# Weights' exponentials two key tiles later in ScalarE's order, and dense pieces between the values of two tiles

### Which function is being tuned?

```python
x = x + attn(layernorm(x))
x = x + ffn(layernorm(x))

def attn(x):                       # centers, inv_var, amplitudes: (heads, 16)
    q, k, v = split(x @ qkv_w.T)
    q_weights = exp(sum((q - centers) ** 2) * inv_var)
    k_weights = exp(sum((k - centers) ** 2) * inv_var)
    logits = einsum('bihs,bjhs,hs->bijh', q_weights, k_weights, amplitudes)
    return einsum('bijh,bjhd->bihd', softmax(logits / temp, axis=2), v) @ out_w.T

def ffn(x):                        # xr, xk: mixes of x with the row before
    return sigmoid(xr @ W_r.T) * (square(relu(xk @ W_k.T)) @ W_v.T)
```

### What does the change do?

ScalarE takes the exponential of the weights after the first exponential of the tick four ticks behind the end of `dist_q`, instead of two. VectorE's two splits, the stores of the parts, and the earliest ticks of the loads that need them each move one tick later. On TensorE, in a gap with the values of two ticks, the dense piece stands between the two ticks' values instead of behind both; gaps with one tick's values stay as they are.

```diff
-        tick = max([tick] + [end(weighed(b, s, i)[0], f"dist_q{s // 2}") + 9 for i in range(NC)])
+        tick = max([tick] + [end(weighed(b, s, i)[0], f"dist_q{s // 2}") + 10 for i in range(NC)])
...
-        tick = max(tick, end(which[0], f"dist_q{which[1]}") + 8)
+        tick = max(tick, end(which[0], f"dist_q{which[1]}") + 9)
...
-                for task, half in DIST_AT.get(tick - 6, ()):
+                for task, half in DIST_AT.get(tick - 7, ()):
                     store_parts(task[1], task[2], half, PARTS_BEFORE[task, half])
...
-                for tick in values_in(gap):
+
+                ticks = values_in(gap)
+                for tick in ticks[:1]:
                     values(tick)
                 for task, name, part in PIECES_AT.get(name_of(gap), ()):
                     if task[0] == "ffn":
                         ffn_piece(task, name, part)
                     else:
                         prep_piece(task, name, part)
+                for tick in ticks[1:]:
+                    values(tick)
...
                 if tick < TICKS:
                     exponentials(2 * tick)
-                for task, half in DIST_AT.get(tick - 2, ()):
+                for task, half in DIST_AT.get(tick - 4, ()):
                     act.wait_ge(step_free, STEP_NO[task, f"dist_q{half}"] + 1)
                     act.activation(weight[:, :, :], weight[:, :, :], ACT.Exp, scale=inv_var[:, half:half + 1]).then_inc(weighted, 1)
...
-                for task, half in DIST_AT.get(tick - 4, ()):
+                for task, half in DIST_AT.get(tick - 5, ()):
                     late_split(task, half, 0)
-                for task, half in DIST_AT.get(tick - 5, ()):
+                for task, half in DIST_AT.get(tick - 6, ()):
                     late_split(task, half, 1)
```

### Where does the old version spend its time?

The page is one execution under the profiler, slowest core; times in us unless marked ns, Lnnn a source line. Parts: engine busy times, 40 slices in busy tenths (PEclk is TensorE's granted clock), DMA queues, the critical chain, the costliest instruction groups (busy, mean ns, idle before and its releaser), DMA issues.

```text
span 2421.7 us, 47370 instructions
## 1 busy us (share of the span) xinstructions
PE 2246.1 (93%) x20782; PEld 934.3 (39%) x20782; DVE 892.4 (37%) x1761; ACT 2011.8 (83%) x2160; POOL 95.6 (4%) x91
## 2 busy tenths in 40 slices
PE   5889998999999999999999999989999999999997
PEld 3333333333334343343443433434333333333334
DVE  4233333234353343433333342443423423423425
ACT  2678888888888898888888888888889999998882
POOL 0000000000000000000000000000000000000000
PEclk9899999999999999999999999999999999999998
DMA  4622315115051421414223141411413031310110
GB/s 132 168 72 80 81 52 123 47 51 125 25 123 45 91 68 43 92 43 92 69 61 78 39 120 45 90 43 45 107 45 69 28 78 31 62 45 17 45 40 24
DMA packets 154834, 165.67 MB, mean 68 GB/s; under 512 B 79248, under 2 KB 105232, under 8 KB 151728
## 3 DMA queue, kind: packets, MB, share of 16 engines
q1 hardware_dynamic: 152512, 162.31, 26.6%
q10 hardware_dynamic: 2096, 0.14, 0.1%
HBM read 86.45 MB, written 75.89 MB: 67 GB/s over the span
## 4 chain that ended last, share of the span: by engine, by line
PE 78%; ACT 12%; DVE 5%; DMA 1%; issue 1%; SPq 1%; ACTq 0%; DVEq 0%
PE ps_pv L681 37%; PE ps_scores L664 21%; PE ps_step L709 18%; ACT probs L982 11%; ACT weight L1042 1%; PE ps_scores L699 1%; DVE weight L1199 1%; PE ps_scores L694 1%; DVE den_all L1397 1%; DVE o_raw L1288 1%; SPq L498 1%; DMA q_parts<-parts 0%; DMA mu<-mu_k 0%; DVE mixed_r L1271 0%; DMA v_kept<-v_rows 0%
## 5 line engine op out<-in xcount | busy, mean ns | idle before, releaser
L982 ACT ACTIVATE probs<-ps_scores 128x1024 f32<-128x1024 f32 x2048 | 1937.5, 1028 | 261.7 <-PE ps_scores L664 260.5
L681 PE MATMUL ps_pv<-probs,vals 128*32 128x512 f32 x8192 | 1070.9, 624 | 22.4 <-DVE o_raw L1288 16.9
L664 PE MATMUL ps_scores<-q_aug,k_aug 49*128 49x512 f32 x4096 | 715.4, 441 | 102.8 <-ACT probs L982 87.0
L664 PEld LDWEIGHTS ps_scores<-q_aug,k_aug 49*128 49x128 f32 x4096 | 339.6, 187 | 535.0 <-ACT probs L982 313.7
L681 PEld LDWEIGHTS ps_pv<-probs,vals 128*32 128x32 f32 x8192 | 254.7, 144 | 449.0 <-issue 373.7
L1397 DVE RECIPROCAL den_all<-den_all 128x512 f32<-128x512 f32 x63 | 210.8, 3347 | 0.6
L1288 DVE COPY o_raw<-ps_pv 128x512 f32<-128x512 f32 x64 | 44.2, 691 | 253.6 <-PE ps_pv L681 253.6
L1199 DVE TENSOR_SCALAR weight<-ps_step,cen_sq 128x512 f32<-128x512 f32 x57 | 42.8, 751 | 238.1 <-PE ps_step L709 238.1
L1221 DVE COPY qk<-ps_step 128x512 f32<-128x512 f32 x56 | 38.7, 692 | 218.4 <-PE ps_step L709 218.4
L1095 POOL TENSOR_TENSOR qk_sq<-qk 128x512 f32<-128x512 f32 x56 | 62.1, 1108 | 1177.7 <-DVE qk L1221 1177.7
L709 PE MATMUL ps_step<-h_t,wqkv 128*32 128x256 f32 x1600 | 107.9, 387 | 0.0
(11 more groups left out here) (200 smaller groups left out, 1117.2 us busy)
## 6 DMA issues: line engine op xcount, KB each, us to landing
q_aug<-q_parts SPq DMA_DIRECT2D x128, 192.0 KB
k_aug<-k_parts SPq DMA_DIRECT2D x30, 768.0 KB, 10.8
k_parts<-parts SPq DMA_DIRECT2D x32, 512.0 KB, 2.8
q_parts<-parts SPq DMA_DIRECT2D x32, 512.0 KB, 3.8
x_ffn<-x SPq DMA_DIRECT2D x18, 512.0 KB, 4.0
v_kept<-v_rows SPq DMA_DIRECT2D x64, 128.0 KB, 2.5
k_parts<-parts SPq DMA_DIRECT2D x32, 256.0 KB, 3.1
q_parts<-parts SPq DMA_DIRECT2D x32, 256.0 KB, 3.8
```

Of the source, the lines that this page charges most:

```text
L664: mm = pe.matmul(ps_scores[:, g % RING, e, :], k_aug[rows, s % 2, pair, kt * P:(kt + 1) * P], q_aug[rows, u % 2, pair, :], start=True, sto ...
L681: mm = pe.matmul(ps_pv[32 * c:32 * c + 32, :], vals[:, s % 2, kt, :, c], probs[:, tick % PROB_SLOTS, c, :], start=(kt == 0), stop=(kt == K ...
L982: act.activation(probs[:, tick % PROB_SLOTS, 2 * pair:2 * pair + 2, :], ps_scores[:, g % RING, :, :], ACT.Exp).then_inc(probs_ready, 1)
```

### How fast was the old version?

| | before |
|---|---|
| time, median of 3 runs (range) | 2422.94 us (2421.9 to 2438.01) |
| profiled execution: time / span | 2423.54 us / 2421.7 us |
| TensorE busy | 2246.1 us (93%) |
| ScalarE busy | 2011.8 us (83%) |
| VectorE busy | 892.4 us (37%) |
| mean granted clock of TensorE | 0.976 |

### What happened to the run time?

Change in run time: -3.3%.

The changed kernel takes 2347.26 us (median of 4 runs, 2345.83 to 2350.51) against 2425.65 us of the kernel before, run beside it (median of 4, 2421.9 to 2438.01). The ratio is 0.967, with a 95% interval of 0.9633 to 0.9707; by the medians the kernel is 78 us faster. The forecast was 2380 us, within 2366 to 2402.

The account below looks back on a forecast made before the run. TensorE was taken as busiest, tied to ScalarE by the ring of three score banks. 2423 - 42 (ScalarE's wait) - 3 (dense pieces) + 2 (later loads and splits, earlier bank requests) = 2380 us, range 2366 to 2402 us.

Parts of the forecast that it names:

- ScalarE's wait goes, its work stays: Before the 28 weights' exponentials, ScalarE's idle 46.0 us (1.64 us each) goes; its 1.15 us of work each stays.
- What TensorE stood in an event before: 2.30 us: At the weights' exponential at 1735 us, TensorE's next score waited 2.30 us because the exponential behind it came late.
- What of ScalarE's work still reaches TensorE: An undisturbed gap leaves ScalarE 0.35 us idle, so about 0.80 us of its 1.15 us still delays TensorE.
- What a stand of TensorE costs: In the 28 events, savings counted only TensorE's waiting, 2.30 - 0.80 = 1.50 us each, 42 us; no busy-time term.
- Dense pieces between the values save 3 us: In gaps joining two units, a 0.61 us dense piece hides part of TensorE's 12.4 us eviction waits: 3 us, estimated.
- things that come one tile later or ask for their bank earlier give back 2 us: Loads and splits one tile later, and pieces asking for their bank earlier, may cost 2 us.
- The way to the other side: VectorE stands at its split ahead of evictions, TensorE waits for its bank: 2.1 us in 28 events, 59 us; 2440 us.

### Why was the prediction wrong in its size?

The change makes the kernel 78 us faster (2425.65 to 2347.26 us) because ScalarE no longer waits, 1.64 us in the mean of 28 events, for distances that TensorE and VectorE have yet to finish. That wait held up a scores' exponential, and TensorE stood 2.30 us for it in 27 of the events; in 16 of these events its clock fell to half, and the matmuls behind the stand ran slower. With TensorE's order put back, so that the dense pieces stood behind the values again, the kernel took 2346.91 us; with only the dense pieces moved it stayed at 2419.84 us beside 2423.24 us of before. The forecast had ScalarE's wait as the cause and the direction right, and the size too small: 2380 us, 43 us faster, with a range from 2366 us.

- **ScalarE's wait goes, its work stays.** Right: 46.0 us of idle time in 28 events became 0.0, and the work of 1.15 us is still there.
- **What TensorE stood in an event before: 2.30 us.** Right: 27 of the 28 events have one wait of 2.30 us, 62.2 us in all.
- **What of ScalarE's work still reaches TensorE: 0.80 us for each event, so 1.50 us saved in each, 42 us in all.** The direction was right, the 0.80 us too large. The waits within 6.5 us of a weights' exponential add up to 13.7 us after the change, 0.49 us for each of 28 events. So the waits in the events fell by 48.5 us; all of TensorE's waits for the scores' exponentials in this stretch fell by 50.1 us (71.0 to 20.9).
- **What a stand of TensorE costs: its idle time and nothing else.** This was the step that failed. The forecast took it for granted that TensorE works at the same speed before and after, and had no term for its busy time. TensorE's busy time fell by 18.8 us with the same matmuls (2246.1 to 2227.3 us). The granted clock tells why: with 16 of the 27 long stands before it fell to 1.2 GHz, and 16 matmuls that take 1.95 us took up to 3.65 us; after the change it fell in 4 of 27 events. The mean clock before, 0.976, stood in the table, and no term was made of it. The event in which the forecast read its 2.30 us was one of those without a drop. What shows it to be the stands is a run with the whole change and 1.38 us of useless work of ScalarE ahead of each weights' exponential: the kernel took 2404.87 us, the clock was back at 0.976, and of 57.6 us lost, 27.8 us were TensorE's waits and 27.6 us its busy time.
- **Dense pieces between the values save 3 us, and things that come one tile later or ask for their bank earlier give back 2 us.** Both too small to be measured in the time. When only the pieces were moved, the waits for the eviction of the sums fell from 12.4 to 7.2 us and the waits at the dense pieces grew from 4.0 to 6.5 us, but the ratio was 0.999 (0.9969 to 1.0011).
- **The way to the other side: VectorE stands at its split, which moved by one tile only while the exponential moved by two.** It did not come: the trace after shows no wait of VectorE's split for any of the 28 exponentials of the main loop. Its price of 2.1 us an event was worked out from no row.

With the two terms at their measured size, 50 us of waits and 19 us of busy time, the sum is 69 of the 76.0 us by which the profiled executions differ. Most of the rest lies behind the last event: from its distances to the end the kernel took 687.3 us before and 682.5 us after. With TensorE's order put back, where the whole gain was there, it took 686.7 us, so this part is not shown to come from the change.

### What carries over to other kernels?

An engine that waits in order for something it could take up later passes its wait on to all that stands behind it; move the item to where its input has long been ready. Here one key tile later did as much as two (2347.9 and 2347.26 us). When the engine that stands for it is TensorE, price its stands twice: once as idle time, and once as the half speed that may follow. A mean granted clock under 1, here 0.976, can hold such a cost: look where in the span the clock falls, and whether a wait that your change removes stands right ahead of it. When you compare sums of a kind of wait, keep those at the events that you change apart from those elsewhere.

### What did the runs show of the hardware?

The share of events with a drop of the clock went with how TensorE stood in them (the first event of each kernel left out). During or soon behind one stand of 2.30 us it fell in 16 of 27 events of the kernel before, and in 14 of 27 with only the dense pieces moved. Equal stands did not always have equal effects: in the kernel before, such a stand was followed by 3.65 us for 16 matmuls in one case, at 463 us, and by an undisturbed 1.95 us in the other, at 1737 us.

The clock also fell behind short, split stands. In the kernel with useless work of ScalarE put in, waits of 1.24 and 0.42 us with scores in between were followed by matmuls at half speed (3.65 us for the 16 of the values). After the change, all four drops belong to the six events in which three waits of 0.42 us came in a row, one every 0.9 us; none of the other 21 events had one.

And the clock moves between runs of one kernel: the four runs after the change had mean clocks of 0.984 to 0.987, and the one with 0.984 was the slowest (2350.51 us).
